# Attention A: rows stacked by SBUF-to-SBUF transfers, projection in halves, row-max mask on VectorE, scores contracting over 48 and 50 rows

### What does this kernel compute?

```python
x = x + attn_a(layernorm(x))      # the change acts here only
x = x + ffn(layernorm(x))         # ternary weights, thresholds from mean |w|
x = x + attn_b(layernorm(x))
x = x + ffn(layernorm(x))

def attn_a(x):                    # x: (4, 512, 256), 16 heads of 16 dims
    q = concat(heads(x @ Wq_sem.T), rope(heads(x @ Wq_geo.T)))   # 8 + 8 dims
    k = concat(heads(x @ Wk_sem.T), rope(heads(x @ Wk_geo.T)))
    v = heads(x @ Wv.T)
    scores = where(causal, q @ k.T / sqrt(16), lowest)
    return (softmax(scores) @ v).reshape(B, S, 256) @ Wo.T
```

### Which lines change?

The group rows go straight from `parts` to `qs` and `ks`, 12 transfers of 32 rows for each group, issued by SyncE, except for the keys of group 0, which ScalarE issues (`stack_rows`); `qs` and `ks` are no longer filled, and the scores contract over 48 rows (pass 1) and 50 rows (pass 2). The maxima go straight from `mT` to `qs`. The projection is done in two halves of two groups each, both of queries and keys, with its weights loaded in two transfers, and GpSimd makes the rests for the second half, of `wv` and of `wo_a`. V comes right behind the projection. In pass 1 VectorE adds the mask while it takes the maximum (`tensor_tensor_reduce`); in pass 2 the mask is added by one bf16 product for each bank. TensorE's order is head by head: pass 1 of head n, pass 2 of head n-6. The sums and thresholds of the feed-forward weights are taken later.

```diff
-    scratch = nc.dram_tensor("qk_parts", (2, NG, 2 * DH, GH * S), F32, kind="Internal").ap()
-    mscratch = nc.dram_tensor("max_parts", (NG, MROWS * GH * TB, P), F32, kind="Internal").ap()
...
+        maskrow = sb("maskrow", [P, S])
...
+        masked = xn[:, :, :].rearrange("p (u t) c -> p u (t c)", u=2)
...
+        PJ_BANKS = ((2, 3, 4), (5, 6, 7))
+        STEPS = NG * GH
+        LAG = 6
+        STACKED = 12 * 16
...
+        def stack_rows(eng, g, s):
+            q, at = g // 2, 64 * s + 32 * (g % 2)
+            slots = ((0, 2), (1,)) if s == 0 else ((0, 1), (2,))
+            for a in range(2):
+                for y in (1, 0):
+                    if a == 0:
+                        eng.wait_ge(pj_hi, 2 * q + (1 if y else 2))
+                    else:
+                        eng.wait_ge(pj_lo, 2 * q + (1 if y else 2))
+                    for slot in slots[a]:
+                        row = slot * DH + y * HALF
+                        eng.dma_start((qs, ks)[s][row:row + HALF, g, :, :].rearrange("p h t -> p (h t)").bitcast(F32),
+                                      parts[at:at + 32, q, a, y]).then_inc(stack_in[g], 16)
...
+            for k in range(KD):
+                sp.dma_start(wqk_raw[:, k * 768:(k + 1) * 768], wqk[k * P:(k + 1) * P, :]).then_inc(wqk_in[k], 16)
...
+            sp.wait_ge(ones_in, 16)
+            sp.dma_start(ks[KROWS:KROWS + MROWS, :, :, :].rearrange("p k h t -> p (k h t)").bitcast(F32),
+                         ones).then_inc(ks_ones, 16)
+            sp.dma_start(w12_raw[:, 0], w12[0].rearrange("(k p) f -> p k f", p=P)).then_inc(ffn_in[0], 16)
+            stack_rows(sp, 0, 0)
+            stack_rows(sp, 1, 0)
+            stack_rows(sp, 1, 1)
+            for g in (2, 3):
+                stack_rows(sp, g, 0)
+                stack_rows(sp, g, 1)
+            sp.dma_start(w12_raw[:, 1], w12[1].rearrange("(k p) f -> p k f", p=P)).then_inc(ffn_in[1], 16)
+            sp.dma_start(w3_raw, w3.rearrange("(f p) c -> p f c", p=P)).then_inc(ffn_in[2], 16)
...
-            for s in range(2):
-                sp.wait_ge(pj_lo, 2 * (s + 1))
-                for g in range(NG):
-                    sp.dma_start(scratch[s, g].rearrange("(a y d) (h t) -> (d h) (a y) t", a=2, y=2, h=GH),
-                                 parts[32 * g:32 * (g + 1), s].rearrange("p a y t -> p (a y) t")).then_inc(pj_out[g], 16)
-            sp.wait_ge(ks_ones, 1)
-            sp.wait_ge(qs_zero, 3)
-            for g in range(NG):
-                sp.wait_ge(pj_out[g], 2 * 16)
-                for s, slot, first, n in ((0, 0, 0, 2), (1, 0, 0, 1), (1, 1, 0, 2), (0, 2, 0, 1)):
-                    sp.dma_start((qs, ks)[s][slot * DH:(slot + n) * DH, g, :, :].rearrange("p h t -> p (h t)").bitcast(F32),
-                                 scratch[s, g, first * DH:(first + n) * DH, :]).then_inc(stack_in[g], 16)
-            for k in range(NG):
-                sp.wait_ge(m_copied, k + 1)
-                sp.dma_start(mscratch[k], mT[:, :]).then_inc(m_out, 16)
-                sp.wait_ge(m_out, 16 * (k + 1))
-                sp.dma_start(qs[KROWS:KROWS + MROWS, k, :, :].rearrange("p h t -> p (h t)").bitcast(F32),
-                             mscratch[k].rearrange("(a r) c -> a (r c)", a=MROWS)).then_inc(m_in[k], 16)
...
+            pool.memset(maskrow[:, 0:S - P], 0.0).then_inc(mask_zero, 1)
+            pool.memset(vg[:, :, :, :], 0.0).then_inc(vg_pad, 1)
+            pool.wait_ge(vg_pad, 1)
+            pool.memset(vg[:, :, :, DH:DH + 1], 1.0).then_inc(vg_pad, 1)
...
-            pool.wait_ge(ln_rstd, 2)
-            pool.memset(ks[:, :, :, :].bitcast(F32), 1.0).then_inc(ks_ones, 1)
-            pool.wait_ge(ks_ones, 1)
-            pool.memset(qs[:, 2:NG, :, :].bitcast(F32), 0.0).then_inc(qs_zero, 1)
...
+            for k in range(KD):
+                pool.wait_ge(wq_hi, KD + k + 1)
+                pool.tensor_tensor(split_view(big_lo, k, 1), wqk_of(k, 1), split_view(big_hi, k, 1).bitcast(F32),
+                                   ALU.subtract).then_inc(wq_lo1, 1)
+            pool.wait_ge(wa_hi, 1)
+            pool.tensor_tensor(wv_lo[:, :, :].rearrange("p k c -> p (k c)"), wv_raw,
+                               wv_hi[:, :, :].rearrange("p k c -> p (k c)").bitcast(F32), ALU.subtract).then_inc(wa_lo, 1)
+            pool.wait_ge(wa_hi, 2)
+            pool.tensor_tensor(woa_lo[:, :, :].rearrange("p k c -> p (k c)"), woa_raw,
+                               woa_hi[:, :, :].rearrange("p k c -> p (k c)").bitcast(F32), ALU.subtract).then_inc(wa_lo, 1)
+            def thresholds():
+                pool.wait_ge(tot_out, 1)
+                pool.tensor_scalar(thr[:, 0, :], total[:, :], 1.0 / (FF * DM), Q_EPS, ALU.mult, ALU.add).then_inc(thr_set, 1)
+                pool.wait_ge(thr_set, 1)
+                pool.tensor_scalar(thr[:, 1, :], thr[:, 0, :], 0.5, None, ALU.mult).then_inc(thr_set, 1)
+                pool.tensor_scalar(thr[:, 2, :], thr[:, 0, :], -0.5, None, ALU.mult).then_inc(thr_set, 1)
+                pool.wait_ge(thr_set, 3)
+            def below(w):
+                pool.tensor_scalar(quantized[w], raw[w], thr[:, 2, w:w + 1], None, ALU.is_lt).then_inc(below_set, 1)
+            thresholds()
             for w in range(3):
-                pool.tensor_scalar(quantized[w], raw[w], thr[:, 2, w:w + 1], None, ALU.is_lt).then_inc(below_set, 1)
+                below(w)
...
+            def parts_high(q):
+                act.wait_ge(pj_rot, q + 1)
+                act.activation(parts[:, q, 0, 1].bitcast(F32R), rot[:, q, 1], ACT.Copy).then_inc(pj_hi, 1)
+                act.wait_ge(pj_mm, 3 * q + 3)
+                act.activation(parts[:, q, 0, 0].bitcast(F32R), bank[PJ_BANKS[q][2]], ACT.Copy).then_inc(pj_hi, 1)
+            parts_high(0)
+            stack_rows(act, 0, 1)
+            parts_high(1)
+            act.wait_ge(vg_pad, 2)
+            for i in range(2):
+                act.wait_ge(v_mm, i + 1)
+                act.activation(vg[:, 2 * i:2 * i + 2, :, 0:DH], bank[V_BANKS[i]].rearrange("p (t h d) -> p t h d", t=2, d=DH),
+                               ACT.Copy).then_inc(v_out, 1)
+            sum_weights(0)
...
-                    act.wait_ge(m_out, 16 * k)
+                    act.wait_ge(m_in[k - 1], 16)
                 act.activation(mT[:, :], bank[TR_BANK][0:MROWS * GH * TB, 0:P], ACT.Copy).then_inc(m_copied, 1)
-            def exps(k, g):
+                act.wait_ge(m_copied, k + 1)
+                act.wait_ge(p1_red, 12 * (k + 1))
+                act.dma_start(qs[KROWS:KROWS + MROWS, k, :, :].rearrange("p h t -> p (h t)").bitcast(F32), mT[:, :]).then_inc(m_in[k], 16)
...
-            for k in range(NG + 2):
-                if k >= 2:
-                    ot_out(k - 2)
-                if k + 1 < NG:
-                    max_out(k + 1)
-                for g in range(GH):
-                    if k < NG:
-                        exps(k, g)
-                    if k == 4 and g == 2:
-                        attended_high(0)
+            for u in range(STEPS):
+                exps(u)
+                if u % 4 == 2 and u // 4 + 1 < NG:
+                    max_out(u // 4 + 1)
+                if u in (8, 9):
+                    sum_weights(u - 7)
+                if u == 12:
+                    act.wait_ge(as_tot, 1)
+                    act.activation(total[:, :], bank[0][:, 0:3], ACT.Copy).then_inc(tot_out, 1)
+                if u % 4 == 2 and u >= 6:
+                    ot_out((u - 6) // 4)
+                if u == 13:
+                    attended_high(0)
+            ot_out(NG - 1)
...
-            def row_max(k, g):
+            def row_max(n):
+                g = n % GH
                 for j, (to, its) in enumerate(P1_BANKS):
-                    dve.wait_ge(p1_mm, 12 * k + 3 * g + j + 1)
-                    if g == 0 and j == 0 and k >= 1:
-                        dve.wait_ge(m_split, 2 * k)
+                    dve.wait_ge(p1_mm, 3 * n + j + 1)
+                    if g == 0 and j == 0 and n:
+                        dve.wait_ge(m_split, 2 * (n // GH))
+                    if 3 * n + j >= 2:
+                        dve.wait_ge(p1_red, 3 * n + j - 1)
                     c = 0
                     for it in its:
-                        last = dve.reduce_max(mx[:, TB * g + it:TB * g + it + 1], bank[to][:, c:c + (it + 1) * P], AX.X)
-                        c += (it + 1) * P
+                        w = (it + 1) * P
+                        last = dve.tensor_tensor_reduce(masked[:, (3 * n + j) % 2, c:c + w], bank[to][:, c:c + w], maskrow[:, S - w:S], 1.0, -3.0e38,
+                                                        ALU.add, ALU.max, mx[:, TB * g + it:TB * g + it + 1])
+                        c += w
                     last.then_inc(p1_red, 1)
...
+            for n in range(STEPS):
+                row_max(n)
+                if n % GH == GH - 1:
+                    split_max(n // GH)
+                if n == 14:
+                    normalise(0)
```

(234 more changed lines are left out.)

90 lines of the change are left out of this document (18 added, 72 removed).

### What does the profiler show before the change?

How to read it: one execution, slowest core, us unless ns; L and a number is a source line. 1 busy time by engine, 2 the same in 40 slices (tenths; PEclk the granted TensorE clock), 3 DMA queues, 4 the chain that set the end, 5 groups by cost and what they waited for, 6 DMA issues and landing times.

```text
span 326.1 us, 4702 instructions; the slowest of 8 cores (316.1 to 326.1 us)
## 1 busy us (share of the span) xinstructions
PE 268.0 (82%) x1677; PEld 220.8 (68%) x1677; DVE 212.9 (65%) x422; ACT 148.4 (46%) x309; POOL 140.4 (43%) x122
## 2 busy tenths in 40 slices
PE   6149156869999877978889979879896998989885
PEld 4038154547555555867778979869796997979765
DVE  5984405965473137697469695885969588676444
ACT  1212620014457631431369573826676375856332
POOL 2931097000000002197547855929486583733310
PEclk9858875996999999997999998979997799999998
DMA  6930999910005100025000040200303000000000
GB/s 172 315 118 1 223 156 131 128 17 2 5 2 203 59 2 0 2 62 197 2 0 1 2 146 0 97 19 13 133 2 113 0 3 1 2 0 0 2 0 32
DMA packets 7445, 19.24 MB, mean 59 GB/s; under 512 B 1272, under 2 KB 3576, under 8 KB 7032
## 3 DMA queue, kind: packets, MB, share of 16 engines
q1 hardware_dynamic: 7424, 18.96, 22.9%
HBM read 16.53 MB, written 2.42 MB: 58 GB/s over the span
## 4 chain that ended last, share of the span: by engine, by line
PE 47%; DVE 23%; DMA 9%; issue 8%; POOL 8%; ACT 3%; SPq 0%; DVEq 0%; POOLq 0%; ACTq 0%
PE psum L1050 9%; PE psum L1359 8%; PE psum L1121 4%; PE psum L1210 4%; DVE xn L692 4%; PE psum L1101 4%; PE psum L1134 4%; PE psum L1385 3%; DMA qs<-qk_parts 3%; DVE attn L877 3%; DVE kst L884 2%; DMA max_parts<-mT 2%; PE psum L1221 2%; POOL ninv L411 2%; POOL kvinv L407 1%
## 5 line engine op out<-in xcount | busy, mean ns | idle before, releaser
L748 DVE TENSOR_REDUCE mx<-psum 128x1 f32<-128x512 f32 (+1 forms) x64 | 27.1, 484 | 24.8 <-PE psum L1103 24.4
L327 POOL TENSOR_TENSOR varied<-mv,eps 128x2 f32<-128x2 f32 (+1 forms) x8 | 1.8, 222 | 79.6 <-DVE mv L683 79.6
L581 ACT ACTIVATE relu<-psum,bias,scale 128x256 f32<-128x256 f32 x64 | 31.8, 568 | 6.5 <-PE psum L1346 4.8
L368 POOL TENSOR_TENSOR w_lo<-w_raw,w_hi 128x512 fp32r<-128x512 f32 (+1 forms) x24 | 29.3, 1232 | 11.8 <-DVE w_hi L817 11.8
L1359 PE MATMUL psum<-attn,vsb 128*128 128x256 f32 x128 | 34.3, 416 | 0.0
L513 ACT ACTIVATE U<-psum 128x512 f32<-128x512 f32 (+1 forms) x48 | 22.0, 526 | 20.5 <-PE psum L1123 20.5
L1101 PE MATMUL psum<-ks,qs 128*128 128x512 f32 (+1 forms) x64 | 24.4, 463 | 7.4 <-DMA qs<-qk_parts 6.4
L877 DVE TENSOR_TENSOR attn<-relu 128x512 f32<-128x512 f32 x32 | 27.6, 868 | 4.1 <-ACT relu L581 4.1
L1359 PEld LDWEIGHTS psum<-attn,vsb 128*128 128x128 f32 x128 | 26.0, 213 | 3.5
L403 POOL TENSOR_TENSOR kvinv<-kvss,expo 128x8 f32<-128x8 f32 x8 | 13.1, 1636 | 29.4 <-DVE kvss L924 29.4
L1121 PE MATMUL psum<-qs,ks 128*128 128x512 f32 (+1 forms) x64 | 21.3, 420 | 2.4 <-DMA qs<-max_parts 2.4
(11 more groups left out here) (201 smaller groups left out, 799.4 us busy)
## 6 DMA issues: line engine op xcount, KB each, us to landing
w_raw<-in_wb SPq DMA_DIRECT2D x8, 896.0 KB, 4.5
ffn_raw<-in_w SPq DMA_DIRECT2D x3, 768.0 KB, 13.1
qk_parts<-U SPq DMA_DIRECT2D x8, 256.0 KB, 5.3
qs<-qk_parts SPq DMA_DIRECT2D x4, 256.0 KB, 11.6
ks<-qk_parts SPq DMA_DIRECT2D x4, 256.0 KB, 13.4
qw_raw<-in_wq SPq DMA_DIRECT2D x4, 256.0 KB, 4.8
U<-in_wqk SPq DMA_DIRECT2D x1, 768.0 KB, 8.9
xres<-in_x SPq DMA_DIRECT2D x2, 256.0 KB, 3.9
```

The source lines that it names most:

```text
L368: pool.tensor_tensor(w_lo[p % 2][:, at], w_raw[p % 2][:, at], w_hi[p % 2][:, at].bitcast(F32), ALU.subtract).then_inc(w_lo_set, 1)
L581: act.activation(relu[hh][:, j, :], bank[SIM_BANKS[j // 2]][:, (j % 2) * OWN:(j % 2 + 1) * OWN], ACT.Relu, bias=bias[p % 2][:, j, hh:hh + ...
L748: last = dve.reduce_max(mx[:, TB * g + it:TB * g + it + 1], bank[to][:, c:c + (it + 1) * P], AX.X)
```

### How fast was the old version?

| | us |
|---|---|
| device time, median of 3 runs (lowest to highest) | 330.67 (324.12 to 332.28) |
| profiled execution: span of the slowest core, 7 | 326.1 |
| profiled execution: spans of all cores | 316.1 to 326.1 |
| busy in that span: TensorE, VectorE, ScalarE, GpSimd | 268.0, 212.9, 148.4, 140.4 |
| chain that ended last: TensorE, VectorE, DMA, issue, GpSimd, ScalarE | 47%, 23%, 9%, 8%, 8%, 3% |
| mean granted TensorE clock, core 7 | 0.914 |

### What did the forecast say?

A serial chain, not one engine, bounds the kernel to attention A's end; scores near 28, heads to 65, exponentials near 75, output projection near 88 against 121.87: 34 us off 330.67, a little kept back, gives 297 us, range 284 to 311.

### Faster or slower?

The edit cost 7.2% of the run time.

The changed kernel takes 351.89 us (median of 6 runs, 348.8 to 354.01) against 330.39 us for the kernel before beside it: a ratio of 1.0721, 95% interval 1.0657 to 1.0784. The ratio is formed from the fast executions of each kernel alone, so it is not the quotient of the two medians, which is 1.065. The forecast was 297 us, 34 us less; it became 21.5 us more. The profiled execution took 348.8 us, with a span of 346.8 us on core 4.

A forecast was written before the change was run, and what follows sets the result against it.

The forecast's parts named there:

- Pass over the heads at 2.2 us each, set by VectorE: Middle: VectorE adds the mask, four operations a head, 2.2 us; 16 heads and four splits take 37 us, to 65.
- its rival: Slower case: add-and-max at over twice the reduction's time, 5 us a head, TensorE at lower clock; kernel 340 us; slower 0.02.
- twelve mask products a group gone from pass 1: Middle: twelve products a group no longer carry the mask; VectorE adds it instead, four operations a head.
- Projection earlier by 9 us: Start: xn operations take about 1.5 us instead of 10.69, so the projection begins near 13 instead of 22.01.
- Stacking hides behind the projection and V; scores from 28 us: Start: 12 direct transfers hide behind the projection's second half and V; scores begin near 28 us instead of 51.35.
- The first maxima hide in the lag of six heads: Middle: the 6.89 us trip of the first maxima is hidden by the lag of six heads.
- Late weight sums: the output projection ends 18.5 us behind the threshold: Tail: threshold near 69.5, three GpSimd comparisons of 4156 ns to 82, VectorE's ternary operation to 84, output projection near 88.
- Everything behind the output projection unchanged: Behind the end of attention A: nothing is edited there, so the whole gain of 34 us comes before it.

### Why was the prediction wrong?

The prediction was that scores would begin 23 us earlier, that 16 heads would then pass at VectorE's pace, and that the kernel would take 297 us. It took 351.89.

**The main cause is the contraction over 48 and 50 rows** in the score products, which are made twice: pass 1 for the row maxima, pass 2 with the maxima subtracted. With these rows TensorE ran most of pass 2 at its lower clock, though it had no idle time there. With the rows alone changed in the kernel before, it went from 329.7 to 389.83 us, and TensorE was busy for all of 80 us at a granted clock of 0.50 (1.2 of 2.4 GHz). With the rows put back to 128 in the changed kernel, and filled by engines that were idle, it went from 351.89 to 326.58 us; pass 2's 261 instructions took 36.69 us of TensorE at 0.91 instead of 63.12 us at 0.60. The added rows hold only zeros and ones and contribute nothing to a score, and at full clock they cost pass 1 nothing: its four products of a head took 0.83 us over 48 rows (changed kernel, in the stretch where the clock was up) and 0.83 us over 128. From the two chains (start us, us, what):

```profile
90.93 0.83 PE psum L1148 x4
```

```profile
78.10 0.83 PE psum L1156 x4
```

The rows make up 25.3 of the 55 us between forecast and measurement, and the whole of the loss against the kernel before; a backlog of transfers, below, makes up 13.9 more, and the last 15.7 were not tried by themselves. The Trainium skill, "TensorE: Matmul & The Clock Gate", section "What's actually happening", says that "the default state is throttled, and activity releases the throttle"; the section doesn't speak of rows. Here an engine that was always busy stayed at 0.50, so busy time is not by itself what releases it, and the measurement decides.

Point by point:

- *Pass over the heads at 2.2 us each, set by VectorE.* This is the step that failed. The sum priced VectorE and ScalarE and no row of TensorE: the column count of the scores is unchanged, and the prediction took for granted that the clock is too. It named a fall of the clock only in its rival, and there tied it to a slow add-and-max. (It also counted twelve mask products a group gone from pass 1; the kernel before had sixteen, 64 in all, and nothing in the sum rests on it.) The add-and-max was not slow (487 ns, where the old reduction took 484; a head of pass 1 took 1.65 to 1.77 us, from 36.36 to 38.01 to 39.78 to 41.55 us for three heads). TensorE was: with both passes running, a head took 3.9 us at the lower clock (one pass-1 block starts at 65.92, the next at 69.82) and 2.5 us in the short stretch at the upper one (88.47, then 90.93), and pass 2 took 63 us in all, 21.3 more than before.
- *Projection earlier by 9 us.* Right. With GpSimd's fills gone, the second pair of operations on xn took 0.73 us where it had taken 10.69, and the projection began at 12.33 us instead of 22.01.
- *Stacking hides behind the projection and V; scores from 28 us.* Mis-sized by 7 us: they began at 35.41, with TensorE idle from 25.7. The forecast gave the transfers no price. One carries 64 KB and takes 0.66 to 0.7 us to issue, and while they were on their way, from 19.12 to 46.20 us, the queues moved 64 GB/s with half of the DMA engines' time in use. By estimate from these figures that is about 1 us each (65,536 bytes / 64 GB/s = 1.02 us). The window of the changed kernel, then that of the two trips through DRAM before, which used all engines:

```profile
19.12:46.20 27.08, 13.38 (x57) 9.74 (x55) 11.85 (x41) 4.53 (x8) 1.27 (x1) 0.66 0.52 64
```

```profile
35.86:51.35 15.49, 5.55 (x26) 5.35 (x26) 1.27 (x2) 5.87 (x12) 10.71 (x6) 0.67 0.99 175
```

  The Trainium skill, "DMA: Bandwidth & Descriptors", section "Why a DMA increments its semaphore by 16 and not by 1", says that a transfer is spread over the largest number of engines up to 16 that divides the slowest dimension of both sides. A transfer here has 32 rows on one side and 8 on the other, so 8 engines by that rule; the share of 0.52 agrees.
- *The first maxima hide in the lag of six heads.* Wrong: they took 14.68 us, and pass 2 waited for them until 63.14. They were issued at 48.42 us, when many of the 48 stacking transfers were still on their way. Loading two of the three feed-forward weights later shortened the transfer only to 11.48 us; leaving the last two groups unstacked, at 128 rows, let pass 2 start at 50.72 instead of 62.93 us and brought the kernel from 326.58 to 312.65 us.
- *Late weight sums: the output projection ends 18.5 us behind the threshold.* Nearly right as a length, wrong in its terms. In the changed kernel the sums were complete at 119.69 and the projection ended at 140.76, 21 us later. The prediction let the last comparison end at 82 and the last ternary operation at 84 us, so 2 us for it and nothing for the other two; two of the three took 4.5 us, and they stood ahead of the work that TensorE waited for. VectorE's and GpSimd's groups in that stretch (120 to 136 us; busy us, mean ns):

```profile
L775 DVE SCALAR_TENSOR_TENSOR w12q<-ffn_raw,thr,w12q 128x1536 fp32r<-128x1536 f32 x2 | 9.1, 4535 | 11.0 <-POOL w12q L375 11.0
L775 DVE SCALAR_TENSOR_TENSOR w3q<-ffn_raw,thr,w3q 128x1536 fp32r<-128x1536 f32 x1 | 1.9, 1889 | 0.0
```

```profile
L375 POOL TENSOR_SCALAR w12q<-ffn_raw,thr 128x1536 fp32r<-128x1536 f32 x2 | 8.3, 4156 | 0.1
L375 POOL TENSOR_SCALAR w3q<-ffn_raw,thr 128x1536 fp32r<-128x1536 f32 x1 | 4.8, 4778 | 0.0
```

  The two that ran beside a comparison took 4.5 us, the one that ran when the comparisons were over 1.9; in the kernel before, with the comparisons over by 54.2 us, all three ran from 95.06 us and took 1.81 each. The Trainium skill, "GPSIMD Engine Reference", section "Specifications", says that GpSimd shares its SBUF interfaces with VectorE and names VectorE's instructions with two SBUF inputs among those that contend; these operations have two, and the trace agrees. No run took the comparisons away, so that the sharing is the cause is argued, not shown.
- *Everything behind the output projection unchanged.* Right within 2 us: 204.2 us before, 206.0 after.

What is left between 312.65 us (128 rows, two groups not stacked) and the 297 us forecast lies in three places. The first score came at 35.5 instead of 28 us. From there to the last score product it took 54.1 us, where the forecast had 47 to its last exponentials. From there to the end of the output projection it took 16.9 us, where the forecast had 13 and the kernel before 9.9. None of the three was tried by itself.

### What carries over to other kernels?

Before padding is taken away from a contraction, look at the granted clock of the stage and price its products at the lower level as well: here the padded rows cost pass 1 no time at full clock (0.83 us for a head's products with and without them), and without them TensorE fell to half. Many small transfers have a pace of their own, here about 1 us each by estimate, and a 16 KB transfer issued behind them waited 14 us, even from another engine's queue; so count what stands ahead of the small transfer that the chain needs. Work that is moved later on two engines is priced with both running.

### What did the runs show of the hardware that was not expected?

- Products over 48 and 50 rows kept the granted clock at 0.50 through 80 us without any idle time of TensorE; over 128 rows the same stage ran at 0.92, although the added rows are zeros and ones. Products of 512 columns took 792 ns in the one case and 527 in the other. Such products can run at the upper clock: in the changed kernel they did from 86 to 92 us (1.00), behind a run of value products over 128 rows, until the clock fell with the engine still busy. Where between 50 and 128 rows the change lies was not tried, nor was either pass by itself.
- 64 KB transfers from 32 partitions to 8 kept half of the DMA engines' time in use (share 0.52) and moved 64 GB/s.
- A VectorE operation on 128x1536 elements with two SBUF inputs took 4.5 us beside a GpSimd comparison and 1.8 to 1.9 us without one.
